# FFN attention of one core: side work placed in other groups of the turn, sums and turned maxima copied by ScalarE at other places

## The edit

The products for Q, K and V are issued one to a group (groups 6 to 13) and no longer four to a group (6 and 15). ScalarE copies the sums of the first half after the second exponential of group 9 and no longer after group 8, and those of the second half after the second exponential of the next turn. The turned maxima are copied by ScalarE and no longer by VectorE, and use both banks of `SIDE`. VectorE's side work is issued in other groups: normalising over groups 3 and 4, the statistics of the next input in 7 and 8, the cuts of the maxima in 1 and 8, the router's steps in 9, 11, 12 and 14, and the placement in 15. Waits are moved with the banks.

```diff
-    G_LAST, G_FIRST = 0, 12
+    G_LAST, G_FIRST = 1, 8
+    MT_LAST, MT_FIRST = 3, 10
...
+        PREFIX = SIDE[0][:, S // 2:S]
+
+        def mT_bank(half):
+
+            return SIDE[half].bitcast(BF16)[:, 0:S]
...
             # ScalarE
+            def evacuate_mT(a, half):
+                act.wait_ge(mT_filled, a * HALVES + half + 1)
+                wait(act, m_stored, (a * HALVES + half) * 16)
+                act.activation(mT[:, :], mT_bank(half)[0:PARTS * HH, :], ACT.Copy).then_inc(mT_ready, 1)
...
-            FRONT = {5: evacuate_hsT, 6: evacuate_qk}
-            POST = {3: evacuate_aoT, 8: router_exp}
+            FRONT = {5: evacuate_hsT, 7: evacuate_q, 9: evacuate_k}
...
                             act.activation(PT[:, i % 8, :], score_bank(e, i)[:, :], ACT.Exp).then_inc(probs_ready, 1)
+                        if p is not None and g == 0 and i % HQ == 1:
+                            pv_out(p, 1)
+                        if e is not None and g == HH + 1 and i % HQ == 1:
+                            pv_out(e, 0)
+                        if e is not None and g == MT_LAST + 1 and i % HQ == 0:
+                            evacuate_mT(e, 1)
+                        if s is not None and g == MT_FIRST + 1 and i % HQ == 0:
+                            evacuate_mT(s, 0)
+                        if p is not None and g == 10 and i % HQ == 0:
+                            router_exp(p)
...
-                    if e is not None and g == HH:
-                        pv_out(e, 0)
-                if e is not None:
-                    pv_out(e, 1)
...
             # VectorE
-            FRONT = {2: refine, 3: normalise}
-            AHEAD = {14: statistics, 15: deviation}
+            AHEAD = {7: statistics, 8: deviation}
...
-            POST = {1: divide(0), 2: divide(1), 8: logits, 9: compare_experts, 10: rank_experts,
-                    11: weigh_experts, 13: place}
+            POST = {1: divide(0), 2: divide(1), 9: logits, 11: compare_experts, 12: rank_experts,
+                    14: weigh_experts, 15: place}
...
+                        if f is not None and g == 2:
+                            refine(f, s_front, i % HQ)
+                        if f is not None and g in (3, 4) and i % 2 == 0:
+                            normalise(f, s_front, (g - 3) * 2 + i % HQ // 2)
...
-                        if e is not None and g == G_LAST + 4 and i % HQ == 1:
-                            evacuate_mT(e, 1)
-                        if s is not None and g == G_FIRST + 2 and i % HQ == 0:
-                            evacuate_mT(s, 0)
...
             # TensorE
-            FRONT = {5: turn_hs, 6: project_qk, 7: release_front, 15: project_v}
-            POST = {1: turn_pv, 3: turn_ao, 4: release_ao, 8: router,
-                    12: prefix, 14: release_post}
+            POST = {1: turn_pv, 3: turn_ao, 9: router, 14: prefix}
+
+            def front(a, g, n):
+                if g == 5:
+                    turn_hs(a, n)
+                if 6 <= g < 10 and n == 2:
+                    project_qk(a, g - 6)
+                if 10 <= g < 14 and n == 2:
+                    project_v(a, g - 10)
...
-                    if e is not None and g == G_LAST + 3:
+                    if e is not None and g == MT_LAST:
...
-                    if s is not None and g == G_FIRST + 1:
-
+                    if s is not None and g == MT_FIRST:
+                        pe.wait_ge(q_ready, min(s + 2, END))
```

More of the change, by code:

```diff
@@ L488, in evacuate_hsT, with evacuate_q @@
                     act.activation(hsT[:, c, :], SIDE[c], ACT.Copy).then_inc(hsT_ready, 1)
-            def evacuate_qk(a):
+            def evacuate_q(a):
                 wait(act, q3_ready, a)
@@ L495, in evacuate_qk, with evacuate_k @@
                                scale=SCORE_SCALE).then_inc(q_ready, 1)
+            def evacuate_k(a):
                 wait(act, k3_ready, a)
@@ L513, in pv_out @@
                 act.activation(PVS[:, half, :], PVB[:, :], ACT.Copy).then_inc(pvs_ready, 1)
-            FRONT = {5: evacuate_hsT, 6: evacuate_qk}
-            POST = {3: evacuate_aoT, 8: router_exp}
+            FRONT = {5: evacuate_hsT, 7: evacuate_q, 9: evacuate_k}
             def turn(e, s, f, p, par=None):
                 for g in range(GROUPS):
-                    if e is not None:
-                        for i in range(g * HQ, (g + 1) * HQ):
+                    for i in range(g * HQ, (g + 1) * HQ):
+                        if e is not None:
                             act.wait_ge(sce_filled, e * SC + i + 1)
@@ L531, in turn @@
                         evacuate_fold(FOLDS_EARLY + g // 2)
-                    if p is not None and g in POST:
-                        POST[g](p)
-                    if e is not None and g == HH:
-                        pv_out(e, 0)
-                if e is not None:
-                    pv_out(e, 1)
+                    if p is not None and g == 3:
+                        evacuate_aoT(p)
             def begin_folds():
@@ L629, in split_maxima @@
                     dve.tensor_tensor(m3[:, :, 2, :], mres[:, :, :], m3[:, :, 1, :], ALU.subtract).then_inc(m3_ready, 1)
[L631 to L634, removed]
             def divide(n):
@@ L654, in logits @@
                 dve.wait_ge(router_filled, a + 1)
-                s.own(dve.tensor_tensor(L[:, :, :], SIDE[1][:, 0:T * E].rearrange("p (t e) -> p t e", e=E),
+                s.own(dve.tensor_tensor(L[:, :, :], SIDE[0][:, 0:T * E].rearrange("p (t e) -> p t e", e=E),
                                         w["logit_b"][:, :].unsqueeze(1).to_broadcast([P, T, E]), ALU.add))
@@ L708, in place @@
                     dve.wait_ge(prefix_filled, a + 1)
-                    prefix = SIDE[0][:, 0:T * E].rearrange("p (t e) -> p t e", e=E)
+                    prefix = PREFIX[:, 0:T * E].rearrange("p (t e) -> p t e", e=E)
                     s.own(dve.tensor_tensor(row[:, :, :], prefix,
                                             start_row[:, :].unsqueeze(1).to_broadcast([P, T, E]), ALU.add))
-                    s.own(dve.tensor_tensor(start_row[:, :], start_row[:, :], SIDE[0][:, T * E:(T + 1) * E], ALU.add))
+                    s.own(dve.tensor_tensor(start_row[:, :], start_row[:, :], PREFIX[:, T * E:(T + 1) * E], ALU.add))
                 if n != 2:
@@ L744, in turn @@
                             EARLY[g](f, s_front, i % HQ)
-                        if f is not None and g in FRONT:
-                            FRONT[g](f, s_front, i % HQ)
+                        if f is not None and g == 2:
+                            refine(f, s_front, i % HQ)
+                        if f is not None and g in (3, 4) and i % 2 == 0:
+                            normalise(f, s_front, (g - 3) * 2 + i % HQ // 2)
                         if ahead is not None and g in AHEAD:
@@ L806, in turn_hs @@
                     pe.wait_ge(hs_ready, a + 1)
+                    wait(pe, aoT_ready, a - 2)
+                if n == 2:
                     wait(pe, v_ready, a)
@@ L822, in project_qk @@
                     last.then_inc(filled, 1)
[L824 to L828, removed]
             def project_v(a, t):
                 if t == 0:
-                    wait(pe, mT_ready, (a - 1) * HALVES + 1)
+                    pe.wait_ge(k_ready, a + 1)
                 for c in range(DC):
@@ L842, in turn_pv @@
                     pe.wait_ge(pvs_ready, (a + 1) * HALVES)
+                    wait(pe, rows_ready, a)
+                    pe.wait_ge(mT_ready, min((a + 1) * HALVES + 1, END * HALVES))
+                    if a + 2 == END:
+                        pe.wait_ge(q_ready, END)
                 if t == 2:
@@ L850, in turn_pv, with turn_ao, router @@
                     last.then_inc(pvT_filled, 1)
-            def turn_ao(a, t, par):
-                if t == 0:
[L854 to L861, removed]
+            def turn_ao(a, n, par):
+                if n < 2:
+                    return
+                if n == 2:
+                    pe.wait_ge(ao_ready, (a + 1) * 2)
+                for t in range(2 * (n - 2), 2 * (n - 1)):
+                    last = pe.transpose(SIDE[0][:, t * P:(t + 1) * P], AO[par][:, t, 0:LAT], ident[:, :])
+                if n == 3:
+                    last.then_inc(aoT_filled, 1)
+            def router(a, t, par):
+                if t == 0:
                     pe.wait_ge(aoT_ready, a + 1)
-            def router(a, t, par):
-                last = pe.matmul(SIDE[1][:, t * E:(t + 1) * E], aoT[:, t * P:(t + 1) * P], w["logit_w"][:, :],
+                    pe.wait_ge(q_ready, min(a + 4, END))
+                last = pe.matmul(SIDE[0][:, t * E:(t + 1) * E], aoT[:, t * P:(t + 1) * P], w["logit_w"][:, :],
                                  start=True, stop=True)
@@ L873, in prefix @@
                     pe.wait_ge(chosen_ready, a + 1)
-                    pe.matmul(SIDE[0][:, 0:(T + 1) * E], w["before_b"][:, :], chosen[:, :, :].rearrange("p t e -> p (t e)"),
```

(9 more changed lines are left out.)

## What the kernel has to compute

```python
Q = (hs @ q_w + q_b).reshape(B, S, H, HD).transpose(0, 2, 1, 3)      # H = 16
K = (hs @ k_w + k_b).reshape(B, S, H, KPH).transpose(0, 2, 1, 3)     # KPH = 8
V = (hs @ v_w + v_b).reshape(B, S, H, KPH).transpose(0, 2, 1, 3)
scores = jnp.einsum('bhsk,bhtk->bhst', Q[..., :KPH], K) / math.sqrt(KPH)
attn = jax.nn.softmax(scores, axis=-1)
ao = jnp.einsum('bhst,bhtv->bhsv', attn, V)
...
mla_out = ao @ o_w + o_b
probs = jax.nn.softmax(mla_out @ router_w + router_b, axis=-1)
topw, topi = jax.lax.top_k(probs, TOPK)                              # 2 of 8 experts
...
x = x + 0.5 * ffn(layernorm(x))      # B, S, D = 8, 512, 256; called twice, linear attention between
```

## Where the time went without the edit

| | us |
|---|---|
| median of 3 runs | 2122.82 (2121.97 to 2124.51) |
| the profiled execution's own time | 2126.62 |
| span of its profile | 2124.9 |
| TensorE busy | 1848.9 (87%) |
| VectorE busy | 1515.6 (71%) |
| ScalarE busy | 924.2 (43%) |
| GpSimd busy | 685.9 (32%) |

### Profiler output for the unedited kernel

One profiled execution on the slowest core, in us unless ns is written; L12 is line 12 of the kernel. 1 busy time (PEld: TensorE's weight loads), 2 busy tenths in 40 slices (PEclk: granted clock), 3 DMA queues, 4 the chain that ended last, 5 costly groups with the idle time before them and its releaser, 6 DMA issues. The chain is left out here.

```text
span 2124.9 us, 39009 instructions
## 1 busy us (share of the span) xinstructions
PE 1848.9 (87%) x12520; PEld 1017.7 (48%) x12520; DVE 1515.6 (71%) x3845; ACT 924.2 (43%) x1694; POOL 685.9 (32%) x852
## 2 busy tenths in 40 slices
PE   4899999999949995999999993799999999679990
PEld 2543333333238884466666672223333332268880
DVE  2678988888446664788888762878889888346665
ACT  1046666666812221444444441066666666512220
POOL 2221333331336663222222111222333331246660
PEclk9679999999969997899999996699999999889995
DMA  8436343331012224011110005436333330023227
GB/s 192 78 53 134 62 76 68 64 62 30 23 63 72 72 72 156 21 41 41 41 41 31 12 12 108 87 66 142 67 62 68 65 61 19 29 90 122 81 69 247
DMA packets 146420, 154.13 MB, mean 73 GB/s; under 512 B 18828, under 2 KB 134540, under 8 KB 145868
## 3 DMA queue, kind: packets, MB, share of 16 engines
q1 hardware_dynamic: 122406, 107.60, 22.8%
q0 software_dynamic: 12928, 34.49, 4.9%
q10 hardware_dynamic: 10886, 9.55, 2.0%
HBM read 86.75 MB, written 58.34 MB: 68 GB/s over the span
## 5 line engine op out<-in xcount | busy, mean ns | idle before, releaser
L615 DVE TENSOR_REDUCE f_M<-bank 128x1 f32<-128x512 f32 x1024 | 672.4, 685 | 186.9 <-PE bank L898 176.8
L525 ACT ACTIVATE f_PT<-bank 128x512 f32<-128x512 f32 x1024 | 565.9, 607 | 264.2 <-PE bank L917 259.5
L898 PE MATMUL bank<-f_KS,f_QS 96*128 96x512 bf16 x1024 | 410.2, 406 | 56.7 <-DVE f_M L615 27.1
L917 PE MATMUL bank<-f_QS,f_KS 99*128 99x512 bf16 x1024 | 382.9, 387 | 28.1 <-ACT f_PT L525 16.8
L917 PEld LDWEIGHTS bank<-f_QS,f_KS 99*128 99x128 bf16 x1024 | 100.0, 100 | 390.4 <-ACT f_PT L525 277.3
L927 PE MATMUL bank<-f_PT,f_V 128*32 128x512 f32 x2048 | 273.0, 603 | 0.0
L898 PEld LDWEIGHTS bank<-f_KS,f_QS 96*128 96x128 bf16 x1024 | 102.0, 100 | 178.6 <-DVE f_M L615 112.5
L1359 POOL TENSOR_TENSOR la_V<-la_VP,gate 128x512 f32<-128x512 f32 x32 | 41.2, 1287 | 309.7 <-ACT la_VP L1393 309.7
L1164 PE MATMUL bank<-f_room,f2m_gT 128*128 x568 | 137.8, 386 | 0.2
L1164 PE MATMUL bank<-f_room,f1m_gT 128*128 x568 | 137.7, 386 | 0.1
L454 POOL DMA_INDIRECT routed_rows<-f_AO,f_rows_i x128 | 123.5, 965 | 42.1 <-issue 42.1
(11 more groups left out here) (255 smaller groups left out, 3062.0 us busy)
## 6 DMA issues: line engine op xcount, KB each, us to landing
f_QS<-q_parts SPq DMA_DIRECT2D x192, 64.0 KB
f_KS<-k_parts SPq DMA_DIRECT2D x168, 64.0 KB
xr<-f_xr SPq DMA_DIRECT2D x16, 512.0 KB, 3.2
f_room<-in_L_ffn_w SPq DMA_DIRECT2D x2, 4096.0 KB, 21.2
fc_rows<-expert_rows SPq DMA_DIRECT2D x16, 512.0 KB, 10.9
la_rows<-expert_rows POOLq DMA_DIRECT2D x14, 512.0 KB, 5.2
q_parts<-f_q SPq DMA_DIRECT2D x16, 384.0 KB, 2.5
k_parts<-f_k SPq DMA_DIRECT2D x16, 384.0 KB, 2.5
```

What stands on the lines that cost most here:

```text
L525: act.activation(PT[:, i % 8, :], score_bank(e, i)[:, :], ACT.Exp).then_inc(probs_ready, 1)
L615: dve.tensor_reduce(M[:, t, h:h + 1], SCM[(a * SC + i) % 3][:, :], AX.X, ALU.max).then_inc(scm_drained, 1)
L898: pe.matmul(SCM[(a * SC + i) % 3][:, :], QS[par][0:K_MAX, h, t * P:(t + 1) * P], KS[par][0:K_MAX, h, :], start=True, stop=True).then_inc(s ...
L917: pe.matmul(score_bank(a, i)[:, :], KS[par][0:K_EXP, h, t * P:(t + 1) * P], QS[par][0:K_EXP, h, :], start=True, stop=True).then_inc(sce_fi ...
```

## Timing with the edit

Run time went up by 2.2%.

The changed kernel takes 2169.33 us as the median of 4 runs (2166.91 to 2171.5), the kernel before 2122.64 us (2121.97 to 2124.51). The ratio is 1.0215, with a 95% interval of 1.0201 to 1.0229.

A forecast was written before the change was run, and what follows sets the result against it. Full turns were taken as bound by short waits among TensorE, ScalarE and VectorE, none full. Gains of 2.3 us per turn give 23 us in ten full turns, 9 in six partial, 35 in all: 2088 us, range 2064 to 2114.

The forecast's parts named there:

- forecast gain of 2.3 us a turn: Full attention turn: gains of 2.6 us less 0.3 taken back, about 2.3 us per turn, 23 us over ten full turns.
- What was taken back for the later K: Full turn: VectorE may wait for the next input's load and K's stack loads nearer the turn's end; costs 0.3 us.
- The way to the other side: Statistics wait for input load, next turn for later stack: some 3 us in twelve turns, about 2130 us; slower given 0.08.
- Spreading the products: Products one to a group fall into waits short groups have anyway: about 0.1 us in each of six groups, 0.6.
- The copy of the sums: ScalarE's copy, moved behind the next group's second exponential, gives back about 1.0 us between groups and 0.3 at turn's end.
- Parting VectorE's work in groups 12 and 13: Split of the maxima and row placement, which met there (0.69 us at one wait), are parted: about 0.7 us gained.

## Review

### Why the prediction was wrong

The prediction was 2088 us and faster; the kernel took 2169.33 us, 2.2% more than before. The main cause is a queue's order. The small store of the turned maxima stands behind twelve stack loads on one DMA queue, lands 10.6 us after its issue, and the next turn's first score waits for what is read back from it: 3.27 us in the turn looked at, 2.4 to 4.1 us in twelve turns. With the store and its read back alone moved ahead of the loads the kernel took 2124.45 us instead of 2169.33, and with Q and K projected earlier and the order kept, 2121.73 us. The wait needs both, the order and the later K. The forecast gain of 2.3 us a turn failed as well: with the wait taken away in either way the kernel was as fast as before the change and no faster.

- **What was taken back for the later K (0.3 us a turn): the step that failed.** It saw that K comes later and its stack is loaded nearer the turn's end, and that the next input's load might be late. It did not follow what else is on that queue. Before, the maxima were turned so late that their store was issued at 361.55 us, well behind the last stack load at 348.83 us, and the read back followed 1.7 us later. The change turns them earlier and K later, so the two meet. With the maxima ahead, a turn fell from 64.43 to 60.56 us: in this turn the term was 3.9 us and not 0.3. The Trainium skill, page "DMA: Bandwidth & Descriptors", section "Queues, rings and completion order", says that each DMA engine takes a queue's descriptors in ring order and that a completion count lands only after that engine's earlier writes; the trace agrees, with 10.6 us for the store behind the loads and 2.28 us ahead of them.
- **The way to the other side was near in its price for a turn and wrong in its agents.** It gave some 3 us a turn, where the turn looked at lost 3.9, but 2130 us in all, as it set them against a gain that did not come. It named the later stack and the wait of VectorE's statistics for the next input. With the maxima ahead, the stack held TensorE for 0.51 us; in the changed kernel the statistics waited 4.40 us in one turn and 5.5 us in all between 180 and 600 us.
- **Spreading the products (0.6 us a turn) gave nothing as it was placed.** It took a wait in a group to be worth the same wherever the product stands. The wait is in front of the third pair of scores, the product behind it, and a group with one for Q or K took 3.91 us, 0.80 more than one with none, as when four stood together. Moved behind the second pair (with the maxima ahead) it took 3.71 us, and the kernel 2115.28 us, 0.36% faster than before the change.
- **The copy of the sums (1.3 us a turn) was mis-sized.** The boundary's wait of 1.13 us had two parts, and the larger was ScalarE's wait for the router's logits ahead of the copy: with the copy gone from there, 0.65 us were left. In the kernel before, the copies' new places alone took 0.2 to 0.3 us off a full turn and put 1.6 us on the last sequence's; that kernel took 2123.08 us.
- **Parting VectorE's work in groups 12 and 13 (0.7 us) moved the wait.** The wait of 0.69 us there is gone, but with the maxima ahead TensorE waited 0.52 us for VectorE in group 15, where the placement now stands, and over a full turn its waits for VectorE came to 1.7 us where they had been 1.4. VectorE was not relieved: without its copies of 0.40 us each it was busy 54.24 us of that turn, where it had been 53.32. Groups 0 to 4 took 18.36 us where they had taken 17.25; there the stack's 0.51 us and 0.40 us more of waiting for ScalarE, whose copies came in, make up most of it.
- **The lower clock is a share, not the cause.** Behind the wait of 3.27 us the granted clock was 0.51 for 6 us, nearly all of it at 1.2 GHz; behind eleven of the twelve waits it was 0.50 to 0.72, behind one of 2.64 us it was 1.00 (2.4 GHz). With matmuls put into the wait it stayed at 1.00 and the turn took 62.73 instead of 64.43 us: some 1.4 of the 3.9 us in this turn are the clock's, and 0.3 us came from an earlier first score. The kernel as a whole took 2169.37 us with this filling, as turns without a wait paid 3.0 us for it.

What stays open: the sum of the smaller gains and losses outside the queue. With the maxima ahead they come to nothing within the interval (ratio 0.9999 to 1.0025). In the first layer four full turns took 60.0 to 60.6 us where they had taken 61.3, but the full turn ahead of them 62.9 where it had taken 61.3, and the two turns behind them were 0.6 and 1.1 us longer. No run took these apart.

### What to carry to other kernels

When work moves between groups, follow its DMAs as well as its engine: list each queue in order of issue, and ask what a small transfer on the critical path will stand behind if its neighbours come later or itself earlier. Filling an idle slot means standing inside it: find the very instruction that waits, and put the work in front of it. A wait at a group's boundary can have two owners, so read the engine that held it to the instruction ahead before pricing the removal of one.

### What the runs showed of the hardware that was not expected

Three small VectorE operations took two to three times as long beside GpSimd. With the maxima ahead, the cut of the maxima in group 8 falls into GpSimd's cut of Q. VectorE, then GpSimd, in that kernel:

```profile
329.12 0.38 DVE L643 TENSOR_SCALAR f_m<-f_M 128x32 bf16<-128x32 f32 x1
...
330.14 0.47 DVE L619 TENSOR_SCALAR f_ve<-f_mv 128x4 f32<-128x4 f32 x1
...
331.34 0.51 DVE L647 CAST f_m<-f_mres 128x32 bf16<-128x32 f32 x1
```

```profile
328.30 1.16 POOL L448 TENSOR_TENSOR f_qres<-f_qf,f_q 128x512 f32<-128x512 f32 x1
329.54 1.04 POOL L449 TENSOR_TENSOR f_q<-f_qres,f_zero 128x512 bf16<-128x512 f32 x1
330.65 1.15 POOL L450 TENSOR_TENSOR f_q<-f_qres,f_q 128x512 bf16<-128x512 f32 x1
```

Each of the three ends 0.03 to 0.05 us after a GpSimd operation does (329.50 after 329.46, 330.61 after 330.58, 331.85 after 331.80), and takes 0.38 to 0.51 us where the same operations took 0.16 to 0.17 us (median) in the kernel before. The Trainium skill, page "SBUF — State Buffer", section "SBUF: two separate sides", says that VectorE and GpSimd share a port pair as an exclusive lock, which a VectorE operation needs in a two-port mode or with two inputs in SBUF, and that whichever starts first keeps it for its whole instruction while the other is blocked. These ends fit such a lock, but no run here shows in which mode the three operations ran, and none took GpSimd's work away.
